# Gate stage of a two-layer macaron kernel: halved replacement rows in an HBM table, gathered onto x with addition in place

## The chip, the cores and the metric

The kernel runs on one core of one Trainium2 chip. The metric is device time in microseconds (us) of one execution.

## The reference

x has 8 blocks of 256 tokens of 256 features (fp32). Two layers run over it, each an attention part, a feed-forward part (ffn), and around them half-weighted updates. What matters here is the last part of each layer's second ffn, which the kernel calls the gate. The two gates of the schedule compute, for each token t:

```
scores = norm(x[t]) @ gate_w.T + gate_b            # 626 scores, NV = 625 rows in the pool
i      = argmax(scores)
y      = norm(x[t])        if i == 625
         vector_pool[i,16] otherwise
x[t]   = x[t] + 0.5 * y
```

norm takes off the mean and divides by the root of the variance plus 1e-5. The schedule of the kernel is ffn 0, project 0, attend 0, output 0, ffn 1, gate 0, project 1, retain 1, output 1, gate 1; what changes is in gate 0 and gate 1, with a little in ffn 1.

## The kernel before

x stays in SBUF as 16 tiles of 128 tokens, two tiles (TT = 2) to a block, so a gate stage has NB = 8 blocks. Every engine runs its own instruction stream in program order; the order between engines is made by semaphores. In a gate stage a block b passes:

- DVE, step b-2: statistics and moments of the block (L1194, L1204, ve in L1206).
- POOL, step b-2: root (L1597, rstd = ve to the power -0.5) and normalise in two halves (L1718 subtracts the mean, L1720 multiplies by rstd, both 128x512).
- TensorE, step b-1: turn (L440, four 128x128 transposes); ScalarE copies the result (L821).
- TensorE, step b: for each of the two tiles the scores (L783, and the bias in L787). The turn of block b+1 stands between the tiles, so the second tile's scores wait for POOL's normalised rows of the next block. ScalarE copies each tile's scores to the buffer scores, in the arena work (L1040).
- DVE, step b: save (L1506, L1507), for each tile best (L1492, the maximum) and where (L1500, its index, into found), then choose: safe (L1514, the index clamped to 624), keep 0 (L1516, 0.5 where the index is 625), keep 1 (L1519, 0.5 minus that), kept_by (L1521), kept_scale and kept_shift (L1524, L1525).
- POOL, step b: gather, two indirect transfers (L1728) of 128 rows of 1 KB from the input rows in HBM to the buffer repl, by the index safe.
- ScalarE, step b+1: keeping (L1029), which adds keep 0 times norm(x) to x, and counts up keep_added.
- DVE, step b+1: add (L1535, twice 128x256), which waits for keep_added and for the gathered rows, adds keep 1 times the rows to x, and counts up x_ready.

x_ready is one counter for all updates of x. Those who wait for it: where, before it writes the index of block b, waits until the update of block b-2 is done (found has two places, and the wait costs nothing on DVE, which does that update itself); the statistics of the next stage; SP, which stores each block of the result after gate 1. After gate 0 POOL's stream goes on with the root of project 1's block 1 and DVE's with that block's norm, multiply(0, 1) and the last add; TensorE needs that norm to go on.

SP issues the weights of layer 1 (attention_weights(1), gatew[0]) early in ffn 1, and then waits for the ropes of project 1 (fill_stacks(1)). POOL in ffn has the roots and the bias of each block (L1611). The arena work holds scores from its start to 5008 bytes and repl from 8192 bytes on.

Of the kernel before, what the change touches and what calls it, by code (L numbers as in the profile page):

```python
# [19 lines left out]
P = 128  # L20
# [5 lines left out]
TT = T // P  # L26
# [84 lines left out]
def macaron_kernel(nc, a, out, schedule=SCHEDULE):  # L111
    ctx = ExitStack()
    with ctx:
# [3 lines left out]
        def sem(name):  # L117
            return ctx.enter_context(nc.semaphore(name))
# [96 lines left out]
        repl = part(work, 8192, [2, TT, D])  # L215
        top = sb("top", [P, TT, 8])
        found = sb("found", [P, 2, TT, 8], U32)
        safe = sb("safe", [P, 2, TT, 1], U32)
        keep = sb("keep", [P, 2, 2, TT])
# [19 lines left out]
        def bank(i, *shape):  # L239
# [35 lines left out]
        sc_done, sc_kept, top_step, index_ready, keep_ready, subtracted, keep_added = (  # L275
            sem(n) for n in ("sc_done", "sc_kept", "top_step", "index_ready", "keep_ready", "subtracted", "keep_added"))
        gathered = [sem("gathered0"), sem("gathered1")]
# [85 lines left out]
        def _(sp):  # L363
# [46 lines left out]
            if ("gate", 0) in schedule:  # L410

                sp.wait_ge(exp_done, 8 * NB)
                sp.dma_start(causal, a["c_causal"]).then_inc(in_causal, 16)
                sp.dma_start(gbraw, a["L1_ffn_gate_b"].partition_broadcast(P)).then_inc(in_gate, 16)
                attention_weights(1)

                sp.dma_start(gatew[0], gatew_d).then_inc(in_gatew, 16)
            if ("retain", 1) in schedule:
                fill_stacks(1)
# [396 lines left out]
        def _(act):  # L816
# [205 lines left out]
            def gate(r):  # L1022
                l = NORM_OF["gate", r]

# [53 lines left out]
        def _(dve):  # L1078
# [406 lines left out]
            def gate(r):  # L1485
# [23 lines left out]
                def choose(b, p, part_of):  # L1509

                    n = b + r * NB
                    if part_of == 0:
                        dve.wait_ge(top_step, n * 7 + 5)
                        V.tensor_scalar(safe[:, p, :, :], found[:, p, :, 0:1], float(NV - 1), None, ALU.min).then_inc(index_ready, 1)  # L1514

                        V.tensor_scalar(keep[:, p, 0, :], found[:, p, :, 0], float(NV), 0.5, ALU.is_equal, ALU.mult).then_inc(top_step, 1)  # L1516
                    elif part_of == 1:
                        dve.wait_ge(top_step, n * 7 + 6)
                        V.tensor_scalar(keep[:, p, 1, :], keep[:, p, 0, :], -1.0, 0.5, ALU.mult, ALU.add)  # L1519

                        V.tensor_tensor(kept_by[:], saved[:, 1, :], keep[:, p, 0, :], ALU.mult).then_inc(top_step, 1)  # L1521
                    else:
                        dve.wait_ge(top_step, n * 7 + 7)
                        V.tensor_scalar(kept_scale[:, p, :], kept_by[:], 1.0, None, ALU.add)  # L1524
                        V.scalar_tensor_tensor(out=kept_shift[:, p, :], in0=saved[:, 0, :], scalar=-1.0, in1=kept_by[:],  # L1525
                                               op0=ALU.mult, op1=ALU.mult).then_inc(keep_ready, 1)

                def add(b, p, h, j):

                    n = b + r * NB  # L1530
                    if j == 0:
                        dve.wait_ge(keep_added, n + 1 + START)
                        dve.wait_ge(gathered[p], (h + (r * (NB // 2) + 1)) * (16 * TT))
                    xj = x[:, tile(b, j), :]
                    m = V.scalar_tensor_tensor(out=xj, in0=repl[:, p, j, :].unsqueeze(1), scalar=keep[:, p, 1, j:j + 1], in1=xj,  # L1535
                                               op0=ALU.mult, op1=ALU.add)
                    if j == TT - 1:
                        m.then_inc(x_ready, 1)
# [4 lines left out]
                def step(b, p, h):  # L1543
# [21 lines left out]
                    for j in range(TT):  # L1565
                        if preceding(b):
                            add(b - 1, 1 - p, h - 1 if p == 0 else h, j)
                        if present(b):
                            choose(b, p, j + 1)
# [21 lines left out]
        def _(pool):  # L1591
# [11 lines left out]
            def ffn(r):  # L1603
# [8 lines left out]

                if r == 0:
                    pool.wait_ge(halved, 1)
                else:
                    root(l * NB + 1, 1)

                def step(b, p, h):
# [4 lines left out]
                    if present(b):  # L1623
                        bias(b)
                    if isinstance(b, int) and b == NB - 1:
                        root_next("ffn", r)
# [83 lines left out]
            def gate(r):  # L1710
# [11 lines left out]
                def gather(b, p):  # L1722
                    n = b + r * NB

                    pool.wait_ge(x_ready, b + (u * NB - 1) + START)
                    wait_apart(pool, index_ready, n + 1)
                    for j in range(TT):
                        G.indirect_dma_start(out=repl[:, p, j, :], out_offset=None, in_=a["rows"],  # L1728
                                             in_offset=bass.IndirectOffsetOnAxis(ap=safe[:, p, j, :], axis=0)).then_inc(gathered[p], 16)

                root(l * NB + 1, 1)

                def step(b, p, h):
                    if not isinstance(b, int) or b + 2 < NB:
# [4 lines left out]
                    if present(b):  # L1739
                        gather(b, p)  # L1740
                pipeline_by_two(pool, step)
# [49 lines left out]
```

## Time and profile before

| | |
|---|---|
| three runs, median | 693.2 us (687.03 to 693.45) |
| the profiled execution | 694.54 us, span 692.7 us |
| mean granted clock of TensorE | 0.934 |
| gate 0, about | 405 to 459 us |
| gate 1, about | 635 to 692.7 us |

The profile shows one execution. A line of the timeline gives the start, the duration, the engine, the line of the kernel and the operation; behind "idle before" stands how long the engine sat idle and which instruction's semaphore ended that. "issue" is idle time for which the profile shows no releaser. PE is TensorE's matmul, PEld its weight load, DVE is VectorE, ACT ScalarE, POOL GpSimd, SPq the queue of SyncE. An indirect transfer shows on POOL as the time in which POOL issues it (DMA_INDIRECT); its landing comes later.

### The profile page before, as it was taken

The page shows a single profiled execution, that of the slowest core. Times are in us where ns is not written, and L with a number is a line of the kernel's source. Part 1 is how long each engine was busy: PE and PEld are TensorE (multiplying, and loading weights), DVE is VectorE, ACT ScalarE, POOL GpSimd, SP SyncE. Part 2 cuts the span into 40 slices and gives each one's busy share as a digit, 9 for nine tenths or more (in the row PEclk, how much of TensorE's full clock was granted, in tenths as well). Part 3 has the DMA queues.
Part 4 walks back from the last instruction along what each step waited for, and adds up shares of the span by engine and source line. Part 5 has one row for each costly group of instructions (what it writes and reads, how often), then busy time and mean ns, then how long its engine had stood idle before and what let it go on. Part 6 is the DMA issues. An engine that isn't in the chain of part 4 may idle for free.

```text
span 692.7 us, 13018 instructions
## 1 busy us (share of the span) xinstructions
PE 555.3 (80%) x4500; PEld 398.0 (57%) x4500; DVE 496.2 (72%) x1120; ACT 329.6 (48%) x548; POOL 239.2 (35%) x210
## 2 busy tenths in 40 slices
PE   2689867886888888787599898978996999878883
PEld 1478746663444444465478765567884666566551
DVE  4988557887767776327668589967763579966995
ACT  4567802321766566732667724432334346522542
POOL 1233104566000000000223037625664065662772
PEclk9899989997899999999989999989997589999997
DMA  8500001545000000002200001112446000010223
GB/s 294 175 0 0 1 0 33 140 133 159 25 1 2 1 1 2 1 23 67 92 1 0 0 4 43 45 32 61 123 137 166 2 2 2 2 37 1 70 75 99
DMA packets 41840, 35.58 MB, mean 51 GB/s; under 512 B 3392, under 2 KB 38592, under 8 KB 41792
## 3 DMA queue, kind: packets, MB, share of 16 engines
q1 hardware_dynamic: 40256, 30.75, 14.8%
q0 software_dynamic: 1536, 4.20, 2.1%
q8 instruction: 30, 0.49, 0.3%
q14 instruction: 18, 0.15, 0.1%
HBM read 16.06 MB, written 2.10 MB: 26 GB/s over the span
## 4 chain that ended last, share of the span: by engine, by line
PE 32%; DVE 32%; issue 18%; POOL 8%; ACT 7%; DVEq 1%; DMA 1%; SPq 0%; POOLq 0%; ACTq 0%
DVE turned_x L1214 7%; PE ps L600 6%; DVE mx L1301 6%; PE ps L470 3%; POOL ropes L1651 3%; PE ps L513 3%; PE ps L761 3%; DVE found L1500 3%; PE ps L585 3%; POOL rstd L1597 3%; PE ps L711 2%; PE ps L534 2%; PE ps L440 2%; PE ps L485 2%; DVE top L1492 2%
## 5 line engine op out<-in xcount | busy, mean ns | idle before, releaser
L1597 POOL TENSOR_TENSOR rstd<-ve,powers 128x2 f32<-128x2 f32 x48 | 36.2, 753 | 217.7 <-DVE ve L1206 203.2
L933 ACT ACTIVATE work<-ps,small 128x1024 f32<-128x1024 f32 x64 | 71.1, 1114 | 40.3 <-PE ps L636 40.2
L1301 DVE TENSOR_REDUCE mx<-ps 128x2 f32<-128x512 f32 x128 | 80.6, 683 | 13.2 <-PE ps L513 12.6
L470 PE MATMUL ps<-late 128*128 128x256 f16 x512 | 67.3, 296 | 22.5 <-DVE late L1234 21.6
L600 PE MATMUL ps<-work,vaug 128*32 128x256 f32 (+1 forms) x1024 | 69.1, 391 | 11.2 <-DVE work L1403 5.6
L470 PEld LDWEIGHTS ps<-late 128*128 128x128 f16 x512 | 52.8, 106 | 35.7 <-issue 22.1
L440 PE MATMUL ps<-ident,turned_x 128*128 128x128 f32 x192 | 32.0, 292 | 46.9 <-DVE turned_x L1214 33.4
L1214 DVE TENSOR_SCALAR turned_x<-x,mv,rstd 128x256 f32<-128x256 f32 (+1 forms) x72 | 55.1, 805 | 20.0 <-POOL rstd L1597 20.0
L839 ACT ACTIVATE stacks<-ps,b1s 128x256 f32<-128x256 f32 x128 | 51.5, 468 | 36.0 <-PE ps L470 35.5
L1243 DVE SCALAR_TENSOR_TENSOR stacks<-stacks,small 128x1024 f16<-128x1024 f32 x32 | 48.5, 1515 | 25.6 <-ACT stacks L847 25.6
L485 PE MATMUL ps<-late,stacks 128*128 128x256 f16 x512 | 61.9, 276 | 5.8 <-DVE x L1252 5.8
L513 PE MATMUL ps<-stacks 64*128 64x256 f16 x256 | 48.3, 286 | 19.0 <-DVE mx L1301 14.2
L534 PE MATMUL ps<-turned_x,wqk 128*128 128x256 f32 x256 | 62.5, 390 | 0.0
L1403 DVE TENSOR_TENSOR work<-ps,mT 128x512 f32<-128x512 f32 x64 | 42.3, 679 | 21.5 <-PE ps L711 15.5
L485 PEld LDWEIGHTS ps<-late,stacks 128*128 128x128 f16 x512 | 50.5, 99 | 12.4 <-DVE x L1252 6.4
L440 PEld LDWEIGHTS ps<-ident,turned_x 128*128 128x128 f32 x192 | 21.8, 146 | 61.2 <-DVE turned_x L1214 31.1
L1670 POOL COPY vaug<-vouts 128x512 f32 (+1 forms) x16 | 9.7, 611 | 123.6 <-PE ps L600 123.6
L534 PEld LDWEIGHTS ps<-turned_x,wqk 128*128 128x128 f32 x256 | 48.3, 195 | 7.0 <-issue 1.2
L629 PE MATMUL ps<-stacks 64*128 64x256 f16 x256 | 51.1, 279 | 1.1 <-ACT work L933 1.1
L636 PE MATMUL ps<-mT,late 64*128 64x256 bf16 x256 | 51.0, 278 | 0.0
L600 PEld LDWEIGHTS ps<-work,vaug 128*32 128x32 f32 x1024 | 29.4, 117 | 37.5 <-issue 16.4
L1651 POOL TENSOR_TENSOR ropes<-work,ropes 128x1024 f16<-128x1024 f32 x16 | 34.1, 2133 | 39.2 <-ACT ropes L893 39.2
(133 smaller groups left out, 1150.4 us busy)
## 6 DMA issues: line engine op xcount, KB each, us to landing
stacks<-ropes SPq DMA_DIRECT2D x128, 128.0 KB, 2.4
table<-in_c_tables SPq DMA_DIRECT2D x4, 512.0 KB, 7.8
out_x<-x SPq DMA_DIRECT2D x8, 256.0 KB, 2.2
x<-in_L_attn_x SPq DMA_DIRECT2D x1, 1792.0 KB, 12.7
wqkv<-in_L_attn_w_qkv SPq DMA_DIRECT2D x2, 768.0 KB, 7.0
stacks<-in_w1T SPq DMA_DIRECT2D x1, 1024.0 KB, 5.1
stacks<-in_w2T SPq DMA_DIRECT2D x1, 1024.0 KB, 6.5
vouts<-in_gatewT SPq DMA_DIRECT2D x1, 626.0 KB, 7.4
```

The source lines that it names most:

```text
L440: m = nc.tensor.transpose(tr_bank[:, k, j * P:(j + 1) * P], xn[:, p, j, k * P:(k + 1) * P], ident[:])
L470: m = nc.tensor.matmul(bank(1 + q, 2, T)[:, f2, :], w1q[:, k, ft * P:(ft + 1) * P], xx[:, p, k, :], start=(i == 0), stop=(i == 2 * KT - 1))
L485: m = nc.tensor.matmul(bank(5 + j)[:, 0:D], hx[:, p, ft, j * P:(j + 1) * P], w2q[:, ft, :], start=(ft == 0 and hx is hh), stop=(ft == FT - ...
L513: m = nc.tensor.matmul(bank(base + e, 2, T)[:, i, :], stack[rows, b, pair, 0, j * P:(j + 1) * P], stack[rows, b, pair, 1, :], start=True, ...
L534: m = nc.tensor.matmul(bank(1 + 2 * p + which, KT, T)[:, c, :], wqk[:, k, which, c, :], xT[:, p, k, :], start=(k == 0), stop=(k == KT - 1))
L600: m = nc.tensor.matmul(bank(6)[32 * g:32 * g + 32, cols], vaug[:, p, j, h, :], rhs, start=(j == 0), stop=(j == TT - 1), tile_position=(0, ...
L839: m = nc.scalar.activation(hf[:, p, ft, :], bank(1 + q, 2, T)[:, f2, :], ACT.Gelu, bias=b1s[:, ft:ft + 1], scale=1.0 / XN_SCALE)
L933: nc.scalar.activation(probs[:, q % 2, j], ps[:, 2 + 2 * j:4 + 2 * j, :].rearrange("p a (b n) -> p (a b) n", b=2), ACT.Exp, scale=sc(S_SCA ...
L1214: m = V.tensor_scalar(xn[:, p, j, :], x[:, tile(b, j), :], mv[:, p, j, 0:1], rstd[:, p, j:j + 1], ALU.subtract, ALU.mult)
L1301: V.tensor_reduce(mx[:, p, j, 8 * e + pair:8 * e + pair + 2], bank(base + e, 2, T), AX.X, ALU.max).then_inc(max_done, 1)
L1597: G.tensor_tensor(rstd[:, p, :], ve[:, p, :], powers[:], ALU.pow).then_inc(rstd_ready, 1)
L1651: G.tensor_tensor(rope[:, :, 0:4:3, :], turn1[:, b % 2].rearrange("q w c t -> q c w t"), rope[:, :, 1:3, :], ALU.subtract).then_inc(low_do ...
```

## The change

A table rows_halved in HBM (626 rows of 1 KB) takes the place of the input rows. During ffn 1 SP loads the 625 rows into work, POOL multiplies them by 0.5 and writes a row of zeros, and SP stores both. In the gate stages the index found serves without the clamp, since row 625 is zeros, and keep 1, safe, repl and DVE's add are gone. An indirect transfer with addition brings the halved row onto x itself. As keeping must come first, it is issued in POOL's next step behind keep_added (add_rows), and POOL counts up x_ready when the rows have landed (publish). POOL's gate step is written out for all blocks in place of the loop. choose now waits for keep_added of the block before, in its last part.

```diff
@@
 
         scores = part(work, 0, [TT, NS])
         b1_all = part(work, 0, [F])
-        repl = part(work, 8192, [2, TT, D])
+        zeros_row = part(work, 10240, [D])[0:1]
+        raw_rows = part(work, 0, [5, D])
+        half_rows = part(work, 5120, [5, D])
+        rows_halved = nc.dram_tensor("rows_halved", (NS, D), F32, kind="Internal").ap()
         top = sb("top", [P, TT, 8])
         found = sb("found", [P, 2, TT, 8], U32)
-        safe = sb("safe", [P, 2, TT, 1], U32)
-        keep = sb("keep", [P, 2, 2, TT])
+        keep = sb("keep", [P, 2, TT])
 
         saved = sb("saved", [P, 2, TT])
         kept_by = sb("kept_by", [P, TT])
@@ -414,7 +417,12 @@
                 sp.dma_start(gbraw, a["L1_ffn_gate_b"].partition_broadcast(P)).then_inc(in_gate, 16)
                 attention_weights(1)
 
+                sp.wait_ge(pv_done, QUADS * NB)
+                sp.dma_start(raw_rows[0:NV // 5], a["rows"].rearrange("(p s) d -> p s d", s=5)).then_inc(in_rows, 16)
                 sp.dma_start(gatew[0], gatew_d).then_inc(in_gatew, 16)
+                sp.wait_ge(halves_ready, 2)
+                sp.dma_start(rows_halved[0:NV].rearrange("(p s) d -> p s d", s=5), half_rows[0:NV // 5]).then_inc(halves_stored, 16)
+                sp.dma_start(rows_halved[NV:NS], zeros_row).then_inc(halves_stored, 16)
             if ("retain", 1) in schedule:
                 fill_stacks(1)
             if ("gate", 1) in schedule:
@@ -1021,6 +1029,7 @@
 
             def gate(r):
                 l = NORM_OF["gate", r]
+                act.wait_ge(halves_stored, 32)
 
                 def keeping(b, p):
                     act.wait_ge(keep_ready, b + (r * NB + 1))
@@ -1511,31 +1520,16 @@
                     n = b + r * NB
                     if part_of == 0:
                         dve.wait_ge(top_step, n * 7 + 5)
-                        V.tensor_scalar(safe[:, p, :, :], found[:, p, :, 0:1], float(NV - 1), None, ALU.min).then_inc(index_ready, 1)
-
-                        V.tensor_scalar(keep[:, p, 0, :], found[:, p, :, 0], float(NV), 0.5, ALU.is_equal, ALU.mult).then_inc(top_step, 1)
+                        V.tensor_scalar(keep[:, p, :], found[:, p, :, 0], float(NV), 0.5, ALU.is_equal, ALU.mult).then_inc(top_step, 1)
                     elif part_of == 1:
                         dve.wait_ge(top_step, n * 7 + 6)
-                        V.tensor_scalar(keep[:, p, 1, :], keep[:, p, 0, :], -1.0, 0.5, ALU.mult, ALU.add)
-
-                        V.tensor_tensor(kept_by[:], saved[:, 1, :], keep[:, p, 0, :], ALU.mult).then_inc(top_step, 1)
+                        V.tensor_tensor(kept_by[:], saved[:, 1, :], keep[:, p, :], ALU.mult).then_inc(top_step, 1)
                     else:
                         dve.wait_ge(top_step, n * 7 + 7)
+                        wait(dve, keep_added, n - 1)
                         V.tensor_scalar(kept_scale[:, p, :], kept_by[:], 1.0, None, ALU.add)
                         V.scalar_tensor_tensor(out=kept_shift[:, p, :], in0=saved[:, 0, :], scalar=-1.0, in1=kept_by[:],
                                                op0=ALU.mult, op1=ALU.mult).then_inc(keep_ready, 1)
-
-                def add(b, p, h, j):
-
-                    n = b + r * NB
-                    if j == 0:
-                        dve.wait_ge(keep_added, n + 1 + START)
-                        dve.wait_ge(gathered[p], (h + (r * (NB // 2) + 1)) * (16 * TT))
-                    xj = x[:, tile(b, j), :]
-                    m = V.scalar_tensor_tensor(out=xj, in0=repl[:, p, j, :].unsqueeze(1), scalar=keep[:, p, 1, j:j + 1], in1=xj,
-                                               op0=ALU.mult, op1=ALU.add)
-                    if j == TT - 1:
-                        m.then_inc(x_ready, 1)
 
                 if r == 1:
                     norm(l, 1, 1)
@@ -1562,11 +1556,9 @@
                         multiply(0, 1)
                     if present(b):
                         choose(b, p, 0)
-                    for j in range(TT):
-                        if preceding(b):
-                            add(b - 1, 1 - p, h - 1 if p == 0 else h, j)
-                        if present(b):
-                            choose(b, p, j + 1)
+                    if present(b):
+                        choose(b, p, 1)
+                        choose(b, p, 2)
                 pipeline_by_two(dve, step)
 
             dve.wait_ge(in_ident, 16)
@@ -1610,6 +1602,12 @@
                     xb = x[:, tiles(b), :]
                     G.tensor_tensor(xb, xb, b2h[:].unsqueeze(1).to_broadcast([P, TT, D]), ALU.add).then_inc(bias_added, 1)
 
+                def halve_rows():
+
+                    pool.wait_ge(in_rows, 16)
+                    G.memset(zeros_row, 0.0).then_inc(halves_ready, 1)
+                    G.tensor_scalar(half_rows[0:NV // 5], raw_rows[0:NV // 5], powers[0:NV // 5, 0:1], -1.0, ALU.mult, ALU.mult).then_inc(halves_ready, 1)
+
                 if r == 0:
                     pool.wait_ge(halved, 1)
                 else:
@@ -1622,6 +1620,8 @@
                         root(b + (l * NB + 2), p)
                     if present(b):
                         bias(b)
+                    if r == 1 and isinstance(b, int) and b == 5:
+                        halve_rows()
                     if isinstance(b, int) and b == NB - 1:
                         root_next("ffn", r)
                     if isinstance(b, int) and b == (NB - 1 if r == 0 else 0):
@@ -1719,26 +1719,36 @@
                     pool.wait_ge(subtracted, b + (r * (NB - 2) - 1))
                     G.tensor_tensor(xn[:, p], xn[:, p], rstd[:, p, :].unsqueeze(2).to_broadcast([P, TT, D]), ALU.mult).then_inc(xn_ready, 1)
 
-                def gather(b, p):
-                    n = b + r * NB
-
-                    pool.wait_ge(x_ready, b + (u * NB - 1) + START)
-                    wait_apart(pool, index_ready, n + 1)
+                def publish(b, p):
+
+                    pool.wait_ge(rows_added[p], (b // 2 + (r * (NB // 2) + 1)) * (16 * TT))
+                    pool.sem_inc(x_ready, 1)
+
+                def add_rows(b, p):
+
+                    pool.wait_ge(keep_added, b + (r * NB + 1) + START)
                     for j in range(TT):
-                        G.indirect_dma_start(out=repl[:, p, j, :], out_offset=None, in_=a["rows"],
-                                             in_offset=bass.IndirectOffsetOnAxis(ap=safe[:, p, j, :], axis=0)).then_inc(gathered[p], 16)
-
+                        G.indirect_dma_start(out=x[:, b * TT + j, :], out_offset=None, in_=rows_halved,
+                                             in_offset=bass.IndirectOffsetOnAxis(ap=found[:, p, j, 0:1], axis=0),
+                                             compute_op=ALU.add).then_inc(rows_added[p], 16)
+
+                if r == 0:
+                    pool.wait_ge(halves_stored, 32)
                 root(l * NB + 1, 1)
 
-                def step(b, p, h):
-                    if not isinstance(b, int) or b + 2 < NB:
+                def step(b, p):
+                    if b >= 2:
+                        publish(b - 2, p)
+                    if b + 2 < NB:
                         root(b + (l * NB + 2), p)
                         normalise(b + 2, p)
                     elif b + 2 == NB:
                         root_next("gate", r)
-                    if present(b):
-                        gather(b, p)
-                pipeline_by_two(pool, step)
+                    if b >= 1:
+                        add_rows(b - 1, 1 - p)
+                    if b == NB:
+                        publish(b - 1, 1 - p)
+                unrolled(step)
 
             G.memset(ones[:], 1.0).then_inc(ones_set, 1)
             G.memset(powers[:], -0.5).then_inc(setup_pool, 1)
```

## Rows read from the trace of the kernel before

**Rows 1.** Page: busy us of each engine, share of the span, instructions

```profile
PE 555.3 (80%) x4500; PEld 398.0 (57%) x4500; DVE 496.2 (72%) x1120; ACT 329.6 (48%) x548; POOL 239.2 (35%) x210
```

**Rows 2.** Windows: us, busy PE/PEld/DVE/ACT/POOL, clock, DMA share, GB/s; gate 0, gate 1

```profile
412.00:450.00 38.00, 33.29 (x151) 22.11 (x151) 36.23 (x128) 18.92 (x32) 27.58 (x29) 1.00 0.14 42
...
639.00:674.00 35.00, 30.03 (x137) 19.95 (x136) 32.51 (x114) 16.74 (x28) 26.20 (x28) 1.00 0.23 68
```

**Rows 3.** Timeline of POOL, one step in the middle of gate 0

```profile
428.41 0.72 POOL L1597 TENSOR_TENSOR rstd<-ve,powers 128x2 f32<-128x2 f32 x1
429.11 1.03 POOL L1718 TENSOR_TENSOR turned_x<-x,mv 128x512 f32<-128x512 f32 x1
430.22 1.04 POOL L1720 TENSOR_TENSOR turned_x<-turned_x,rstd 128x512 f32<-128x512 f32 x1
432.06 1.26 POOL L1728 DMA_INDIRECT work<-in_rows,safe  x1 [0.80 <-DVE safe L1514]
433.62 0.94 POOL L1728 DMA_INDIRECT work<-in_rows,safe  x1 [0.31 <-issue]
434.71 0.73 POOL L1597 TENSOR_TENSOR rstd<-ve,powers 128x2 f32<-128x2 f32 x1
```

**Rows 4.** Timeline of DVE in gate 0: ve, index searches, choose and add

```profile
415.04 0.21 DVE L1206 TENSOR_SCALAR ve<-mv 128x2 f32<-128x2 f32 x1
...
422.20 0.09 DVE L1500 MATCH_VALUE_LOAD found<-top,work 128x8 f32 x1
...
431.05 0.23 DVE L1514 TENSOR_SCALAR safe<-found 128x2 uint32<-128x2 uint32 x1
431.20 0.15 DVE L1516 TENSOR_SCALAR keep<-found 128x2 f32<-128x2 uint32 x1
...
431.38 0.48 DVE L1535 SCALAR_TENSOR_TENSOR x<-work,keep,x 128x256 f32 x1
...
431.78 0.16 DVE L1519 TENSOR_SCALAR keep<-keep 128x2 f32<-128x2 f32 x1
431.85 0.15 DVE L1521 TENSOR_TENSOR kept_by<-saved,keep 128x2 f32<-128x2 f32 x1
...
452.41 0.09 DVE L1500 MATCH_VALUE_LOAD found<-top,work 128x8 f32 x1
```

**Rows 5.** Gate 0's waits; the gathers' issues over both gates and their landing

```profile
PEld ps L440 <- POOL turned_x L1720: 7.4, 6, 1.8
...
L1728 POOL DMA_INDIRECT work<-in_rows,safe x32: 942/1002/1295, 413.5 to 686.2; - x32
...
DMA to landing us min/median/max: 2.7/2.9/3.8
```

**Rows 6.** Timeline around ffn 1's end: last bias, first score copy, last sum

```profile
376.60 3.49 POOL L1611 TENSOR_TENSOR x<-x,b2h 128x512 f32<-128x512 f32 x2
...
380.63 1.26 POOL L1611 TENSOR_TENSOR x<-x,b2h 128x512 f32<-128x512 f32 x1 [0.55 <-DVE turned_x L1214]
...
406.36 0.69 ACT L1040 ACTIVATE work<-ps 128x626 f32<-128x626 f32 x1 [3.53 <-PE ps L787]
406.49 0.87 DVE L1252 SCALAR_TENSOR_TENSOR x<-ps,small,x 128x256 f32<-128x256 f32 x2
```

**Rows 7.** Timeline of DVE, end of gate 0 and start of project 1

```profile
454.21 0.80 DVE L1500 FIND_INDEX8 found<-top,work 128x8 uint32<-128x626 f32 x1
...
459.15 0.73 DVE L1214 TENSOR_SCALAR turned_x<-x,mv,rstd 128x256 f32<-128x256 f32 x2 [1.52 <-POOL rstd L1597]
...
466.94 0.87 DVE L1535 SCALAR_TENSOR_TENSOR x<-work,keep,x 128x256 f32<-128x256 f32 x2
```

**Rows 8.** Timeline of DVE, gate 1: searches of blocks 2 and 7, last add

```profile
651.05 0.09 DVE L1500 MATCH_VALUE_LOAD found<-top,work 128x8 f32 x1
...
681.17 0.09 DVE L1500 MATCH_VALUE_LOAD found<-top,work 128x8 f32 x1
...
689.11 0.88 DVE L1535 SCALAR_TENSOR_TENSOR x<-work,keep,x 128x256 f32<-128x256 f32 x2 [3.90 <-DMA work<-in_rows,safe]
```

More of the change, by code:

```diff
@@ L274, in macaron_kernel @@
         out_copied, out_turned, oT_ready, out_done = (sem(n) for n in ("out_copied", "out_turned", "oT_ready", "out_done"))
-        sc_done, sc_kept, top_step, index_ready, keep_ready, subtracted, keep_added = (
-            sem(n) for n in ("sc_done", "sc_kept", "top_step", "index_ready", "keep_ready", "subtracted", "keep_added"))
-        gathered = [sem("gathered0"), sem("gathered1")]
+        sc_done, sc_kept, top_step, keep_ready, subtracted, keep_added = (
+            sem(n) for n in ("sc_done", "sc_kept", "top_step", "keep_ready", "subtracted", "keep_added"))
+        in_rows, halves_ready, halves_stored = (sem(n) for n in ("in_rows", "halves_ready", "halves_stored"))
+        rows_added = [sem("rows_added0"), sem("rows_added1")]
         stored = sem("stored")
```

## The prediction

> **What bounds the kernel now.** I read the page first, for the span and the busy shares: VectorE (DVE) is busy 72% of the span and TensorE 80% [rows 1]. Shares over the whole span don't decide a change that sits in two stages, so the second view is the table of windows over the two gate stages. There DVE is busy 36.2 of 38 us and 32.5 of 35 us, POOL 27.6 and 26.2 us, and TensorE runs at a granted clock of 1.00, its 2.4 GHz level [rows 2]. DVE bounds both stages. The reader should also see POOL: its 27.6 us leave out the time before each first gather, in which it does nothing else either.
>
> The third view is the timeline of one step in the middle of gate 0. On POOL the root starts at 428.41, the two halves of the normalisation end at 431.26, the first gather starts 0.80 us later, the second 1.56 us after the first, and the next root follows at 434.71, 0.15 us after the second gather ends [rows 3]. So POOL's step is 6.30 us with no slack but that 0.15. DVE's step is as long: the index search of each block's first tile starts at 422.20 for block 2 and at 452.41 for block 7, five steps of 6.04 us on average [rows 4]; each step holds two additions, whose starts hold up the next instruction by about 0.4 us each (431.38 to 431.78) [rows 4]. The waits show what hangs on POOL: TensorE's turn of a block waits for POOL's normalised rows in every step, 7.4 us in all [rows 5]. Two engines are thus nearly equal bounds, and taking work off DVE alone would buy little.
>
> **What is removed.** On DVE, per block: two additions (0.4 us of the queue each), the clamp of the index (0.15 us, 431.05 to the next start) and the second keep (0.07 us), about 1.0 us of a 6.04 us step, 16 times [rows 4]. If DVE alone set the pace this would be some 16 us in all.
>
> **What is added.** The table: a load of 640 KB behind attention_weights(1), a zero row, a halving of 125x1280 on POOL in ffn 1, and a store. I cost it at nothing. The halving comes behind bias(5), near 378 us [rows 6]; by the normalisation's 1.04 us for 512 columns [rows 3] it takes at most 1.04 x 1280/512 = 2.6 us, and it pushes back bias(7), at 380.63, whose sum DVE takes at 406.49 (25 us of cover) [rows 6]. ScalarE's new wait for the stored table stands before its score copy at 406.36 [rows 6]: more than 20 us for a store. On SP the new wait has only the zero row's store and the stacks of project 1 behind it, which are not due before gate 0 ends. If the cover were gone, all of gate 0 would start late by the excess.
>
> **What is moved.** The two gathers of a block leave its own step and go to POOL's next one, behind ScalarE's keeping; that operand is there in time in the middle of the stage. What costs is publish. Step b of POOL is publish(b-2), root, normalise(b+2), add_rows(b-1), and the next step's publish(b-1) waits for exactly the rows that add_rows(b-1) has just issued. Nothing of POOL's work lies between. Behind that wait are the root and the normalisation of a later block, for which TensorE, then ScalarE's scores, then DVE wait; and DVE's index search itself now waits for x_ready of two blocks back, which was its own and is now POOL's.
>
> So the landing comes into POOL's step. From issue to landing the gathers took 2.7 to 3.8 us, median 2.9 [rows 5]. POOL's new step: 0.1 for publish, 2.85 from root to the normalisation's end, 0.80 to the first gather, 1.5 to the second, 2.9 until it lands: 8.15 us, against 6.04 before. By the Trainium skill, page "DMA: Bandwidth & Descriptors", section "Anatomy of one DMA — SWDGE (gpsimd) path", a transfer issued by GpSimd takes about 2.0 us plus its bytes over 436 GB/s, 2.3 us for 128 rows of 1 KB; the trace's landings are 0.6 us longer, and by the page the total below would be some 10 us less.
>
> **The sum, gate 0.** First publish: ve(3) is done at 415.25 [rows 4], and with no gather ahead of it the root follows at 415.3; 2.85, 0.8, 1.5, 2.9 and 0.1 later it is 423.5, where DVE searched block 2 at 422.20: +1.3. From there to block 7's search DVE follows publish(1) to publish(5): four steps of 8.15 and one of 6.0 (no normalisation, but the next stage's root: 0.1+0.7+0.8+1.5+2.9), 38.6 us against 30.2: +8.4. The end: publish(6) needs 5.3 us after publish(5) (0.1+0.8+1.5+2.9), publish(7) 5.3 more less the 0.1, then the root of project 1's block 1 (0.75) and DVE's normalisation (0.8): 12.1 us after block 7's search, where before 7.5 passed from 452.41 to 459.88 [rows 4, 7]. TensorE has nothing to do at that place, so +4.6 counts in full. Back comes one pair of additions at 466.94, which stood ahead of project 1's statistics, -0.9 [rows 7]. Gate 0: +13.4.
>
> **Gate 1.** The same first step, +1.3. Block 2's search is at 651.05, block 7's at 681.17, 30.1 us [rows 8]; after the change four times 8.15 and 5.3, 37.9: +7.8. The end: publish(7) comes 10.5 us after block 7's search; before, the last addition was done 8.8 us after it (681.17 to 689.99) [rows 8]: +1.7. Gate 1: +10.8.
>
> Together +24 us. The profiled execution took 694.5 us with a span of 692.7, 1.3 over the median of 693.2 of the three runs shown; 693.2 + 24 is 717, and I say 718, as an addition in place can hardly land sooner than a copy.
>
> **Unknown costs, from both sides.** Each gate has 8 publishes in series, so 16 in all, and each 0.1 us in the gather's time is 1.6 us. Pause before the first gather: 0.80 as now, or 0.31 as between two gathers [rows 3]; I take 0.80, since it stands at the same place behind tensor work; the other end is -8 us. Landing of an addition, which no row shows: 2.7, the quickest copy, to 3.8, the slowest [rows 5]; I take the median 2.9; the ends are -3 and +14 us. The likeliest case's own range is therefore 706 to 732.
>
> **Rivals.** (1) The addition is dearer than a copy. The transfer reads x as well, so a row takes two reads and a write in place of one of each. If POOL's work per gather grows by half, from 0.95 to about 1.4, two gathers and 16 publishes give +15: 733; with slow landings too, 747. For it: what the operation has to do. Against: the second gather's 0.94 to 0.96 us say nothing of how it splits. The Trainium skill, page "Collectives: The Full Stack", section "The bandwidth ceiling: the fold count and why AG ≠ RS ≠ AR", says that an add in a transfer is slow for its two source reads, two read descriptors per chunk, and not for the adding; no row here shows an addition in a transfer, and by the page this rival's longer issue is the case. (2) The other side: the wait at publish is short, because rows have landed when the issue ends. The place is publish alone; the point from which it decides is a landing of 0.8 us after the second start at a pause of 0.80, or 1.3 at 0.31, where POOL's step is back at 6.04. With landings of 0.95 and the short pause the step is 5.75: five steps give -1.5 in each gate, the first search comes 0.9 sooner, the ends save some 0.3 and 1.4, the additions 0.9: about 686. Against it stands the quickest landing of 2.7 us [rows 5]. (3) The change does little: DVE's step stays the bound, because POOL's pause shrinks and landings are short, so that the two halves cancel: 693. This takes two surprises at once.
>
> **How the numbers follow.** A measurement of this kernel can tell about 1% from no change. Likeliest case 66%, 718 (706 to 732). Rival 1 25%, 733 to 747. Rivals 2 and 3 and an unforeseen relief 9%: half of it faster by over 1%, the rest and a little of the likeliest case's low end within 1%. So faster 4%, same 5%, slower 91%. The range from 704 to 736 takes in the likeliest case and rival 1's first form.
>
> **What the profile would show.** Right: on POOL the root waits for the rows' landing in every step, some 2 us after the second gather's end; its step is near 8.15 us; DVE is idle before its index search, released by POOL, with its busy share in the gates down to about 70%; project 1's first turn comes some 13 us later after the start of gate 0. Wrong: steps of DVE under 6 us (rival 2), gathers over 1.3 us on POOL (rival 1), a pause of 0.3 us before the first gather, or ScalarE waiting for the table at gate 0's start. What would make the prediction wrong most easily is the landing of an addition in place.

## The result, and the profile after

| | before | after |
|---|---|---|
| median of four runs | 693.33 us | 730.51 us |
| ratio | | 1.0549 (95%: 1.0441 to 1.0658) |
| profiled execution, span | 692.7 us | 727.4 us |

The change makes the kernel 5.5% slower, 37 us between the medians. An execution can fall into a slower state, whatever the kernel, and one of the four on each side did (712.8 and 752.8 us): the medians count these two and the ratio doesn't, and without them the medians are 693.2 and 729.2 us.

The page of the changed kernel, busy time of each engine and the first line of the chain that ended last, and the same line of the kernel before:

```profile
PE 557.9 (77%) x4500; PEld 399.3 (55%) x4500; DVE 483.9 (67%) x1056; ACT 328.7 (45%) x548; POOL 258.7 (36%) x212
...
PE 31%; DVE 23%; issue 16%; POOL 14%; DMA 9%; ACT 6%; DVEq 1%; SPq 0%; POOLq 0%; ACTq 0%
```

```profile
PE 32%; DVE 32%; issue 18%; POOL 8%; ACT 7%; DVEq 1%; DMA 1%; SPq 0%; POOLq 0%; ACTq 0%
```

Against [rows 1] DVE has 12 us less to do, as meant, and POOL 19.5 us more. In the chain DMA has 9% where it had 1%, and POOL 14% where it had 8%: on the path that sets the end, the kernel now waits for transfers.

The windows over the middle of both gates (us, then busy PE, PEld, DVE, ACT, POOL, granted clock, DMA share, GB/s):

```profile
417.00:470.00 53.00, 39.34 (x155) 25.22 (x154) 33.87 (x112) 20.04 (x34) 34.28 (x29) 0.89 0.20 28
...
660.00:700.00 40.00, 28.35 (x113) 18.46 (x112) 24.60 (x84) 13.28 (x23) 27.15 (x24) 0.91 0.27 53
```

DVE was busy 95 and 93% of such a stretch [rows 2] and is now at 64 and 62%. Neither is POOL full, at 65 and 68%. TensorE's granted clock, 1.00 before, is 0.89 and 0.91, with TensorE busy 74% and 71% of the time where it was 88 and 86%. Where nobody is busy, somebody waits in turn. One step on POOL's timeline shows for what:

```profile
429.69 0.72 POOL L1589 TENSOR_TENSOR rstd<-ve,powers 128x2 f32<-128x2 f32 x1 [2.44 <-DMA x<-rows_halved,found]
430.39 1.03 POOL L1718 TENSOR_TENSOR turned_x<-x,mv 128x512 f32<-128x512 f32 x1
431.50 1.04 POOL L1720 TENSOR_TENSOR turned_x<-turned_x,rstd 128x512 f32<-128x512 f32 x1
432.70 1.60 POOL L1731 DMA_INDIRECT x<-rows_halved,found  x1 [0.16 <-issue]
434.61 1.56 POOL L1731 DMA_INDIRECT x<-rows_halved,found  x1 [0.30 <-issue]
438.56 0.72 POOL L1589 TENSOR_TENSOR rstd<-ve,powers 128x2 f32<-128x2 f32 x1 [2.40 <-DMA x<-rows_halved,found]
```

Beside [rows 3]: root and normalisation are the same 2.85 us; the pause before the first transfer is 0.16 in place of 0.80; the transfers take 1.60 and 1.56 us of POOL in place of 1.26 and 0.94; and the root waits 2.40 us for the rows to land. The step is 8.87 us. The waits of the same stretch of gate 0, longest first (us in total, times, longest):

```profile
DVE found L1509 <- POOLq L1725: 16.8, 5, 3.6
...
PEld ps L448 <- POOL turned_x L1720: 13.5, 6, 4.3
POOL rstd L1589 <- DMA x<-rows_halved,found: 12.0, 5, 2.5
```

L1725 is publish's increment of x_ready. POOL waits for the landing, DVE's index search waits for POOL, TensorE for POOL's normalised rows. choose's new wait for keep_added appears among the waits of neither gate.

The index searches of block 2 and block 7 in gate 0, DVE's restart behind gate 0, and the searches of block 2 and block 7 in gate 1; they answer to [rows 4], [rows 7] and [rows 8]:

```profile
429.65 0.09 DVE L1509 MATCH_VALUE_LOAD found<-top,work 128x8 f32 x1 [3.46 <-POOLq L1725]
...
471.88 0.09 DVE L1509 MATCH_VALUE_LOAD found<-top,work 128x8 f32 x1 [1.85 <-POOLq L1725]
...
485.62 0.73 DVE L1223 TENSOR_SCALAR turned_x<-x,mv,rstd 128x256 f32<-128x256 f32 x2 [8.53 <-POOL rstd L1589]
...
669.57 0.09 DVE L1509 MATCH_VALUE_LOAD found<-top,work 128x8 f32 x1 [3.56 <-POOLq L1725]
...
711.61 0.09 DVE L1509 MATCH_VALUE_LOAD found<-top,work 128x8 f32 x1 [1.94 <-POOLq L1725]
```

From block 2's search to block 7's gate 0 took 30.2 us and takes 42.2; from there to the end of project 1's first norm 7.5 us and now 14.5.

To compare the kernels below without the rest of the program, I take from each timeline two stretches: gate 0 from its first index search to POOL's first root of project 1, and gate 1 from its first index search to the end of the span. They are 49.2 and 55.1 us before (409.16 to 458.39, 637.58 to 692.7) and 70.4 and 73.4 us after (414.49 to 484.86, 654.01 to 727.4): 39.5 us more, a little over the medians' 37, since the pair of additions ahead of project 1's statistics came back outside of them. The rest of the program differs between executions of any kernel here: the stretch between the two gates was 179 us in the profiled execution of before, whose window in retain had a granted clock of 0.60, and 169 us in that of after, with 0.83 in the window that answers to it (rows: us, busy PE, PEld, DVE, ACT, POOL, clock, DMA share, GB/s; before, then after):

```profile
530.00:560.00 30.00, 28.66 (x312) 18.57 (x312) 18.55 (x36) 12.82 (x27) 5.47 (x7) 0.60 0.16 44
```

```profile
556.00:580.00 24.00, 22.66 (x324) 15.20 (x324) 18.41 (x38) 13.21 (x28) 5.58 (x8) 0.83 0.19 53
```

So the two spans, 34.7 us apart, understate the gates. Gate 0 also began 5.3 us later (414.49 against 409.16), but not by the table alone, as e6_wait, a kernel below without the table, began it at 413.06. In the other kernels the stretch took 169 to 175 us, with no order among them.

### The profile page after: what moved, and what is told of

It is laid out like the page before. It is cut to its first block, busy times and chain, and to the rows that moved or that the text cites. A ratio compares the mean times of both kernels' runs of the same rounds, so it can differ in the third digit from the quotient of the medians.

```text
span 727.4 us, 12894 instructions
## 1 busy us (share of the span) xinstructions
PE 557.9 (77%) x4500; PEld 399.3 (55%) x4500; DVE 483.9 (67%) x1056; ACT 328.7 (45%) x548; POOL 258.7 (36%) x212
## 4 chain that ended last, share of the span: by engine, by line
PE 31%; DVE 23%; issue 16%; POOL 14%; DMA 9%; ACT 6%; DVEq 1%; SPq 0%; POOLq 0%; ACTq 0%
DMA x<-rows_halved,found 8%; DVE turned_x L1223 6%; DVE mx L1310 5%; PE ps L608 5%; PE ps L478 5%; POOL x L1731 4%; POOL rstd L1589 4%; PE ps L521 3%; PE ps L769 3%; POOL ropes L1651 3%; PE ps L493 3%; PE ps L542 3%; PE ps L593 2%; PE ps L448 2%; POOL turned_x L1720 2%
## 5 line engine op out<-in xcount | busy, mean ns | idle before, releaser
L1223 DVE TENSOR_SCALAR turned_x<-x,mv,rstd 128x256 f32<-128x256 f32 (+1 forms) x72 | 57.3, 836 | 29.7 <-POOL rstd L1589 29.7
L608 PE MATMUL ps<-work,vaug 128*32 128x256 f32 (+1 forms) x1024 | 64.7, 371 | 11.2 <-DVE work L1412 5.6
L493 PE MATMUL ps<-late,stacks 128*128 128x256 f16 x512 | 63.4, 280 | 5.8 <-DVE x L1261 5.8
L542 PE MATMUL ps<-turned_x,wqk 128*128 128x256 f32 x256 | 65.5, 404 | 0.0
L1731 POOL DMA_INDIRECT x<-rows_halved,found x32 | 50.6, 1582 | 21.8 <-DMA x<-rows_halved,found 15.1
L542 PEld LDWEIGHTS ps<-turned_x,wqk 128*128 128x128 f32 x256 | 50.1, 202 | 8.2 <-issue 1.4
L1049 ACT ACTIVATE work<-ps 128x626 f32<-128x626 f32 x32 | 22.1, 692 | 63.2 <-PE ps L795 44.5
```

The costliest lines, as they stand in the source:

```text
L493: m = nc.tensor.matmul(bank(5 + j)[:, 0:D], hx[:, p, ft, j * P:(j + 1) * P], w2q[:, ft, :], start=(ft == 0 and hx is hh), stop=(ft == FT - ...
L542: m = nc.tensor.matmul(bank(1 + 2 * p + which, KT, T)[:, c, :], wqk[:, k, which, c, :], xT[:, p, k, :], start=(k == 0), stop=(k == KT - 1))
L608: m = nc.tensor.matmul(bank(6)[32 * g:32 * g + 32, cols], vaug[:, p, j, h, :], rhs, start=(j == 0), stop=(j == TT - 1), tile_position=(0, ...
L1223: m = V.tensor_scalar(xn[:, p, j, :], x[:, tile(b, j), :], mv[:, p, j, 0:1], rstd[:, p, j:j + 1], ALU.subtract, ALU.mult)
L1731: G.indirect_dma_start(out=x[:, b * TT + j, :], out_offset=None, in_=rows_halved, in_offset=bass.IndirectOffsetOnAxis(ap=found[:, p, j, 0: ...
```

## The experiments

**Theory.** Two things make the loss, in series in every step: publish waits for a landing that POOL has only just issued, and an addition in place is dearer than a copy, to issue and to land. Rivals: it is the table and its setup; or the transfers themselves are the bound wherever POOL waits; or the place in the step makes the transfers long and not the addition.

**1. Only the wait, in the kernel before (e6_wait).**

```diff
                 def step(b, p, h):
+                    if preceding(b):
+                        pool.wait_ge(gathered[1 - p], ...)
                     if not isinstance(b, int) or b + 2 < NB:
                         root(b + (l * NB + 2), p)
```

> The kernel before with one wait added: at the start of its next gate step POOL waits until its own two gathers (copies, as before) have landed. Nothing else is changed. Theory A (the wait in series is what costs): POOL's step 0.1+2.85+0.8+1.5+2.9 = 8.15 us in place of 6.04 to 6.15, about +12 us in each gate and 2 more at the end of gate 0, about 719 us. Rival (POOL's wait is covered, and the loss of the change comes from the addition and from x_ready being counted on another engine): within 3 us of before.

Measured: 711.5 us beside 690.8, ratio 1.0299 (1.0208 to 1.0390). The wait alone, with copies, costs 20 us, half of the loss. The gates took 60.9 and 63.2 us, 19.8 more than before, with steps of 7.4 to 8.7 us up to block 6. Expected were +26 us, measured +21. Part of the difference may be the pause, which came out in two kinds:

```profile
425.19 1.04 POOL L1728 DMA_INDIRECT work<-in_rows,safe  x1 [0.17 <-issue]
...
433.40 1.20 POOL L1728 DMA_INDIRECT work<-in_rows,safe  x1 [1.18 <-issue]
...
441.21 1.24 POOL L1728 DMA_INDIRECT work<-in_rows,safe  x1 [0.17 <-issue]
```

In this kernel the index of every second block is there before POOL needs it (written by 422.04 for the first of these rows, where POOL's normalisation ends at 425.03), and then the pause is 0.17 us.

**2. Only the addition taken out of the changed kernel (e1_copy).**

```diff
-                        G.indirect_dma_start(out=x[:, b * TT + j, :], out_offset=None, in_=rows_halved,
+                        G.indirect_dma_start(out=repl[:, p, j, :], out_offset=None, in_=rows_halved,
...
-                                             compute_op=ALU.add).then_inc(rows_added[p], 16)
```

> The changed kernel with one thing undone: the indirect transfers copy the halved rows into the old buffer and don't add them onto x (the rows' addition is left out, nothing else does it). Theory A (the addition makes each transfer dearer: 1.56 against 0.95 us to issue, 3.85 against 2.9 us to land): issue and landing go back to 0.95 to 1.2 and 2.9 us, POOL's step from 8.88 to about 7.4 us, 16 publishes give some 20 us back, 706 to 710 us. Theory B (it is the place in POOL's step or the new DVE neighbours that make the transfers long): issue stays at 1.56, step at 8.9, time about 730.

Measured: 708.5 us, ratio 1.0254 (1.0156 to 1.0353). Theory A held: by the ratios the addition accounts for 3 of the 5.5%, some 20 us. The transfers' own rows (ns min/median/max, then us to landing), first of e1_copy, then of the changed kernel:

```profile
L1732 POOL DMA_INDIRECT work<-rows_halved,found x32: 941/951/1297, 422.0 to 698.9; - x32
...
DMA to landing us min/median/max: 2.6/2.8/3.8
```

```profile
L1731 POOL DMA_INDIRECT x<-rows_halved,found x32: 1535/1560/1902, 423.5 to 720.5; - x32
...
DMA to landing us min/median/max: 3.7/3.8/4.2
```

At the same place in the same stream an addition takes 0.61 us more of POOL and lands 1.0 us later than a copy. The step was 7.3 us (7.25 to 7.54), the gates 57.5 and 60.2. The two transfers' extra 0.5 to 0.6 us to the second start and the 1.0 us of landing make 1.6 us a step, 16 times, 25 us; the gates differ by 26.

**3. By row or by byte (e9_row512).**

```diff
+                        G.indirect_dma_start(out=x[:, b * TT + j, 0:D // 2], out_offset=None,
+                                             in_=rows_halved.rearrange("n (a d) -> (n a) d", a=2),
```

> The changed kernel with rows of half the length, 512 bytes: each transfer adds the first half of a row's columns only and takes them from a table read as twice as many rows (the rest of the addition is left out). If the 1.56 us of issue is by row, it stays at 1.56 and the time at about 730 us with a landing 0.1 to 0.3 us shorter; if it is by byte, it falls to about 1.2 us, the landing with it, and 16 publishes give 10 us back.

Measured: 724.1 us in one run.

```profile
L1731 POOL DMA_INDIRECT x<-rows_halved,found x32: 1534/1561/1902, 424.4 to 716.1; - x32
...
DMA to landing us min/median/max: 3.1/3.3/3.6
```

The issue is not by byte: half the bytes leave it at 1.56 us. That it goes by row isn't shown, as every transfer here has 128 rows. The landing fell by 0.5 us, more than expected. POOL's queue (packets, MB, share of the 16 transfer engines) in before, in after, and in this kernel:

```profile
q0 software_dynamic: 1536, 4.20, 2.1%
```

```profile
q0 software_dynamic: 4608, 4.20, 4.2%
```

```profile
q0 software_dynamic: 4608, 2.10, 2.4%
```

For the same 32 transfers and 4.2 MB the additions need 144 packets each where a copy needs 48, and twice the share of the transfer engines. With half the bytes the packets stay at 144.

**4. publish elsewhere in POOL's step (e2_late), and off POOL (e3_sp).** e2_late moves publish(b-2) behind the normalisation. e3_sp gives it to SP:

```diff
+            def publish(r, b):
+                sp.wait_ge(rows_added[b % 2], (b // 2 + (r * (NB // 2) + 1)) * (16 * TT))
+                sp.sem_inc(x_ready, 1)
...
-                    if b >= 2:
-                        publish(b - 2, p)
...
-                    if b == NB:
-                        publish(b - 1, 1 - p)
```

> The changed kernel with publish(b-2) moved behind the root and the normalisation of its step, directly ahead of add_rows(b-1). Theory A (the landing costs because nothing stands between add_rows and publish): the 2.4 us of waiting after the second gather vanish behind 2.85 us of normalisation; POOL's step is 2.85+0.2+1.6+0.3+1.56+0.1 = 6.6 us, two gates give 9 to 11 us each back, about 709 us; the ends of both gates stay as they are. Theory B (the transfers with addition are themselves the bound, wherever POOL waits): step stays over 8 us, time over 722.

> The changed kernel with publish taken off POOL: SP waits for the rows and counts up x_ready. Theory A: step 6.6 us as POOL issues alone, and POOL's root of project 1 no longer stands behind the last two landings (5 to 7 us at the end of gate 0), 1 to 2 us at the end of gate 1: about 698 us. The rest over before (693) is POOL's longer issue (2 x 0.6 us a step against a pause of 0.2 in place of 0.8). Theory B (landing bound): step over 8 us, over 715.

Measured: e2_late 722.1 us, ratio 1.0489 (1.0389 to 1.0588); e3_sp 710.7, ratio 1.0286 (1.0182 to 1.0390). Both came out slower than theory A had them. e2_late's executions spread from 713.2 to 729.8 us, so its time decides little: the two quicker ones, 713.2 and 720.2, lie between theory A's 709 and theory B's 722 and are on average 3.8% over before's 690.8, and the 1.0489 fits neither them nor its gates. These, 63.8 and 66.9 us in the execution of 713.2, are 26 us over before (3.8% again) and 13 us under the changed kernel's, where 18 to 22 were expected; the steps of gate 0 are 7.0 to 7.6 us, where theory A had 6.6 and theory B over 8. So the move helps, by less than expected. e3_sp's gates took 58.6 and 61.8 us. The steps of e3_sp in gate 0, by the index searches of each block, were 6.54, 8.01, 6.53 and 7.75 us from block 2 to block 6, 7.2 on average and not 6.6; e2_late's went down from 7.63 to 7.01. The timeline of e3_sp shows what was missing in the theory, DVE first, then POOL:

```profile
442.50 0.09 DVE L1516 MATCH_VALUE_LOAD found<-top,work 128x8 f32 x1 [2.63 <-SPq L410]
...
447.92 0.72 POOL L1596 TENSOR_TENSOR rstd<-ve,powers 128x2 f32<-128x2 f32 x1 [1.18 <-DVE ve L1222]
```

POOL is free of the wait, but DVE is not: where waits for x_ready of the block two back, since found has two places. ve, root, normalisation, issue, landing, index search and DVE's way to the next ve but one make a loop over two steps. In e2_late too the search waits for publish, 2.0 us a step (434.54, 441.90 and 449.15), and POOL then 0.8 us for ve. That this wait is what holds the step is so far read from the timeline; the next kernel tests it.

**5. found four deep (e7_found4).**

```diff
-        found = sb("found", [P, 2, TT, 8], U32)
+        found = sb("found", [P, 4, TT, 8], U32)
...
-                    wait_apart(dve, x_ready, b + (u * NB - 1))
+                    wait_apart(dve, x_ready, b + (u * NB - 3))
```

> The kernel of e3_sp (SP publishes) with found and its transfers' semaphores four deep in place of two, DVE's gate steps written out, so that the index search waits for the update of four blocks back. Theory A: in e3_sp the landing still sits in a loop over two steps (ve, root and normalisation 2.9, issue and landing 5.9, index search of two blocks on 0.1, DVE until the next ve but one 5.2: 14.1 us for two steps, 7.1 each, as its timeline shows); with four places the loop is gone and POOL's own work sets the pace, 2.85+0.16+1.6+0.3+1.56+0.1 = 6.6 us a step: about 6 us faster than e3_sp, 704 us. Theory B (the step of 7.1 to 7.3 us has another cause, TensorE or POOL itself): no change from e3_sp, 710 us.

Measured: 697.5 us, ratio 1.0100 (1.0055 to 1.0145), 13 us under e3_sp and not 6. The gates took 51.4 and 56.4 us, 12.6 under e3_sp's. The steps, now 6.46 to 6.81 us in gate 0 as POOL's own work has it, give 3.5 of that (from block 2's search to block 7's 33.6 and 33.1 us in e3_sp, 32.0 and 31.3 here), less than the 6 expected. 7.0 come from the first publish, which I had left out: block 2's search came 5.45 and 5.36 us after block 1's, and 9.15 and 8.69 in e3_sp, where it waited for x_ready too. 1.7 come from the end of gate 0. So the index search's wait for x_ready was real, and cost more at the start of a gate than in its steps. With both waits gone, 36 of the gates' 39.5 us are back (by the ratios, 4.5 of the 5.5%), and the additions are still in place. The two causes are therefore no plain sum: with a wait behind it the addition costs 26 us of the gates (e1_copy), and with none the whole change costs them 3.4.

**6. The table alone (e5_table).** The kernel before with table, found as index, no clamp, no second keep; rows copied and added by DVE.

```diff
-                        V.tensor_scalar(safe[:, p, :, :], found[:, p, :, 0:1], float(NV - 1), None, ALU.min).then_inc(index_ready, 1)
...
-                    m = V.scalar_tensor_tensor(out=xj, in0=repl[:, p, j, :].unsqueeze(1), scalar=keep[:, p, 1, j:j + 1], in1=xj,
-                                               op0=ALU.mult, op1=ALU.add)
+                    m = V.tensor_tensor(xj, repl[:, p, j, :].unsqueeze(1), xj, ALU.add)
```

> The kernel before with only the first half of the change: the halved table with its row of zeros, found as the index, no clamp and no second keep; the rows are still copied to the buffer and DVE still adds them (a plain add). Theory A (the table is harmless and its setup hidden; the loss comes from the addition in place and its wait alone): DVE's step 0.2 us shorter, the index 0.25 us earlier for POOL's gather, step about 5.9 in place of 6.1 us, 2 to 3 us faster in all, 688 us, within 1% of before. Theory B (part of the loss is the table's load, halving and store, or the wait for it): slower than before by some us.

Measured: ratio 0.9964 (0.9921 to 1.0007). The rival is out, as far as an interval of 0.4% either way can tell: the table costs nothing that can be seen. The gates were 47.8 and 53.5 us, 3.0 under before.

**7. Versions that might beat both (e10_act, e11_both, e10_again).** e10_act is e5_table with POOL's two passes replaced by one of ScalarE; e11_both is e7_found4 with the same.

```diff
-                    G.tensor_tensor(xn[:, p], xb, mv[:, p, :, 0:1].to_broadcast([P, TT, D]), ALU.subtract).then_inc(subtracted, 1)
-                    ...
+                    G.tensor_tensor(shift[:, p, :], minus_mean[:, p, :], rstd[:, p, :], ALU.mult).then_inc(shift_ready, 1)
...
+                        m = nc.scalar.activation(xn[:, p, j, :], x[:, tile(b, j), :], ACT.Identity,
+                                                 bias=shift[:, p, j:j + 1], scale=rstd[:, p, j:j + 1])
```

> A try for a faster kernel: e5_table with the normalisation of the gate's blocks 2 to 7 moved from POOL (two passes, 2.1 us a step) to ScalarE (one pass per tile, 1.2 us, after two small products on POOL), POOL's and ScalarE's gate steps written out. If POOL's 6.1 to 6.3 us a step held DVE up, DVE's own 5.8 us become the step: 12 steps at 0.2 to 0.3 us, 3 to 5 us faster than before. Rival: ScalarE's longer queue makes the scores late for DVE and eats the gain: no change or slower than e5_table.

> The addition in place as in e7_found4 (SP publishes, found four deep), and the normalisation of blocks 2 to 7 on ScalarE as in e10_act. In e7_found4 POOL's own 6.5 us set the step. Theory (POOL's issue time is then all that was left of the loss in the middle of a gate): POOL's step falls to about 4.6 us, and TensorE's 5.6 us a step (scores of two tiles and one turn) or DVE's 5.2 set it: steps of 5.6 to 5.7, five of them 4 to 5 us a gate; the ends of the gates stay about 2 us each longer than before, as keeping, issue and landing follow one another there. About 687 to 690 us, level with e10_act. Rival: the landing still reaches DVE through keeping or the index, steps stay over 6.2 us, 697 us as e7_found4.

> e10_act once more, beside e11_both on one chip, since the two are expected within 3 us of each other: 0.5% under before, 689 to 691 us where before takes 693. If it is not faster here, its 0.5% was chance.

Measured: e10_act 0.9946 (0.9912 to 0.9979) and, again, 0.9966 (0.9920 to 1.0011), with gates of 46.8 and 52.6 us and steps of 5.62 to 6.14 us in gate 0; e11_both 0.9940 (0.9889 to 0.9991), with gates of 46.1 and 51.4. Both are about half a per cent under before, as expected, e10_act's second interval reaching to no change. Between the two no difference is shown. A step of e11_both on POOL:

```profile
435.69 0.72 POOL L1611 TENSOR_TENSOR rstd<-ve,powers 128x2 f32<-128x2 f32 x1 [0.34 <-DVE ve L1236]
...
437.07 1.66 POOL L1745 DMA_INDIRECT x<-rows_halved,found  x1 [0.17 <-issue]
439.03 1.55 POOL L1745 DMA_INDIRECT x<-rows_halved,found  x1 [0.30 <-issue]
441.30 0.72 POOL L1611 TENSOR_TENSOR rstd<-ve,powers 128x2 f32<-128x2 f32 x1 [0.71 <-DVE ve L1236]
```

POOL now waits for DVE, and the steps of gate 0 are 5.21 to 5.61 us, shorter than those of e10_act, whose additions are on DVE. So in the middle of a gate it is worth something to take them off DVE, once POOL has room and nobody waits for the landing; the ends of the gates give part of it back (7.9 and 13.3 us from block 7's search on, 6.0 and 11.5 before), and in the kernel's time no gain over e10_act is shown.

## Why the prediction was right, and where it wasn't

The direction, the mechanism and the range held: 730.5 us against 718 with 704 to 736, slower by more than 1%. The sum didn't: +24 us was forecast and +37 measured. That the time stayed inside the range was in part luck. With an addition's measured price (0.4 us more to the second start, 0.9 more to land) and the pause as I took it, 16 steps of 1.3 us more would have made 739 us, outside the range; the pause, 0.64 us shorter than taken, brought some 10 us back.

**The wait in series: right.** POOL's root waits for the landing in every step, the index search for POOL, and e6_wait shows that this wait by itself costs 20 us with nothing else changed.

**The price of an addition: the term that was mis-sized.** I took a copy's figures, two starts 1.5 us apart and a landing of 2.9. Measured: 1.9 us from start to start and 3.8, with 1.56 us of issue in place of 0.95. The pause was wrong the other way, 0.80 taken, 0.16 measured: I took it to belong to the place in POOL's stream, and in before it stood where POOL used an index at once. Together the step is 8.87 us and not 8.15. Rival 1, given 25%, had POOL's work per transfer at 1.4 us and 733 us in all; the result lies between the likeliest case and that rival, nearer to the rival, and e1_copy puts some 20 us on the addition alone. The Trainium skill's page "Collectives: The Full Stack", section "The bandwidth ceiling: the fold count and why AG ≠ RS ≠ AR", puts the cost of an add in the reduce step of a collective down to two source reads, with two read descriptors per chunk. The trace agrees in so far as an addition shows more packets than a copy, three times as many; no run here shows which of them are reads. The other rule that was weighed, from the Trainium skill's page "DMA: Bandwidth & Descriptors", section "Anatomy of one DMA — SWDGE (gpsimd) path", gives an estimate of 2.3 us; the measurements are 2.8 to 2.9 for copies and 3.8 for additions, and they decide.

**The middle of the gates.** Forecast +8.4 and +7.8 us from block 2's search to block 7's; measured +12.0 (42.2 against 30.2) and +11.9 (651.05 to 681.17 before, 42.0 after). Four steps of 8.9 us in place of 8.15 and a last one of 6.7 in place of 6.0 (gate 0) and 6.4 in place of 5.3 (gate 1) make the 3.6 and 4.1 us that were missing.

**The first publish.** +1.3 forecast, +2.1 measured in both gates, the addition's price again.

**The ends.** Gate 0 forecast +4.6, measured +7.0 (14.5 against 7.5); gate 1 forecast +1.7, measured +4.3 (15.8 against 11.5 us from block 7's search to the span's end). Two issues and landings follow one another there, each 1.2 us longer than in the sum (0.4 to the second start and 0.9 to land, less 0.15 of pause), and they make the difference. The pair of additions that came back was right (0.9).

**Costed at nothing: right.** The halving took 2.05 us at 382.35 (2.6 was the bound), and e5_table shows no loss.

**A wait that was named but not followed.** The prediction says that the index search waits for x_ready of two blocks back, but treats it as following publish. It is a wait of its own, which holds the step at 7.2 us, and the first publish at 9.2, when POOL doesn't wait (e3_sp against e7_found4). It changed nothing in this sum, and spoiled the expectations of e2_late and e3_sp.

**What the profile was to show.** The root waiting some 2 us after the second transfer (2.4), DVE idle before its search and released by POOL, no wait for the table: seen. The step near 8.15 (8.87), DVE at 70% (64 and 62%), the turn 13 us later (21): off, all one way. Two of the signs named as wrong appeared, transfers over 1.3 us on POOL and the short pause.

**The clock.** The granted clock in the gates fell from 1.00 to 0.89 and 0.91, which the prediction didn't forecast. The changed kernel itself shows that its steps don't follow it. These are the windows of two steps in a row of gate 0, from block 2's index search to block 3's and on to block 4's (columns as in the windows above, the clock third from the end):

```profile
429.65:438.53 8.88, 5.94 (x17) 4.08 (x18) 5.42 (x18) 2.58 (x5) 5.93 (x5) 0.62 0.22 30
438.53:447.41 8.88, 7.36 (x33) 4.58 (x31) 5.15 (x18) 3.33 (x6) 5.96 (x5) 1.00 0.20 30
```

At a granted clock of 0.62 and of 1.00 the step is 8.88 us, and POOL's step above has no wait for TensorE in it. What the clock cost at the ends of the gates is not shown.

## What to carry to other kernels

An addition moved from an engine into a transfer isn't free of its engine: count the issue on POOL and the landing, and look at who now counts up the semaphore that the engine's own next instruction used to satisfy by program order. A wait for a landing belongs where the issuing engine has work of that length in between, or on a queue with nothing else to do; and each buffer that the transfer reads must be deep enough that its reuse doesn't wait for it either. Here SP's queue and the four places of found brought back 36 of the gates' 39.5 us; moving the wait behind POOL's own work (e2_late) brought back 13.

## What the runs showed that I had not expected

- A gather whose index is ready starts 0.16 us behind POOL's last instruction; where POOL had to wait for the index, it started 0.75 to 0.80 us after it was written ([rows 3]; with DVE's clamp of the last block ending at 683.98 the gather began at 684.74). e6_wait has both kinds in one kernel. So the kernel before pays 0.6 us of POOL's step for using an index at once. It isn't the index that takes the time, at least not alone: at the end of gate 0 the changed kernel's gather waits for a landing, with an index long written, and starts at 472.53, 0.65 us after the search that the same publish released:

```profile
472.53 1.56 POOL L1731 DMA_INDIRECT x<-rows_halved,found  x1 [2.96 <-DMA x<-rows_halved,found]
```

- An indirect transfer with addition costs POOL 1.56 us (median) for 128 rows, for 1 KB rows and 512 byte rows alike, against 0.95 for a copy. It lands 3.8 us (3.3 at 512 bytes) after its start against 2.8, with 144 packets against 48.
